# Mixture of experts and 16-head attention on one core: forty instead of thirty-six row gathers issued under the attention's last two sequences

### Which function is being tuned?

```python
def ffn(x, Wg, bg, W1, b1, W2, b2):            # 8 experts, the top 2 count
    probs = softmax(x @ Wg + bg)
    w, idx = top_k(probs, 2);  w = w / sum(w)
    comb = sum(one_hot(idx, 8) * w[..., None], axis=1)
    h = relu(einsum('nd,edh->enh', x, W1) + b1[:, None, :])      # 128 -> 256
    y = einsum('enh,ehd->end', h, W2) + b2[:, None, :]           # 256 -> 128
    return einsum('end,ne->nd', y, comb)

def attn(x):                                   # 16 heads of 8
    xh = x.reshape(16, 512, 16, 8);  xc = xh - mean(xh, axis=1)
    corr = softmax(einsum('bthd,bThd->bhtT', xc, xc))
    return einsum('bhtT,bThd->bthd', corr, xh)

x = x + 0.5 * ffn(layernorm(x), ...)
x = x + attn(layernorm(x))
x = x + 0.5 * ffn(layernorm(x), ...)
```

### What was edited?

The tables that say how many gathers are issued at each of the 16 pace points of sequences 14 and 15, and at each of the 8 expert steps of the four whole jobs. There are 20 in place of 18 in each of the two sequences, and the last whole job has 8 in place of 12. All 96 keep their order; the steps at which the rows are combined, scaled and added (`COMBINED`, `ADDED`) keep their places.

```diff
-COLLECTED = {14: (1, 1, 1, 1, 1, 1, 1, 2) * 2, 15: (1, 1, 1, 1, 1, 1, 1, 2) * 2}
+COLLECTED = {14: (1, 1, 1, 2) * 4, 15: (1, 1, 1, 2) * 4}
 COMBINED = {(14, 2): 0, (15, 0): 1, (15, 2): 2, (15, 3): 3}
-COLLECTS = [(2, 2, 2, 2, 2, 2, 2, 2)] * 3 + [(2, 2, 2, 2, 2, 2, 0, 0)]
+COLLECTS = [(2, 2, 2, 2, 2, 2, 2, 2)] * 3 + [(2, 2, 2, 2, 0, 0, 0, 0)]
 ADDED = {(0, 3): 8, (0, 4): 9, (0, 7): 10, (1, 0): 11, (1, 3): 12, (1, 4): 13, (1, 7): 14, (2, 0): 15,
          (2, 3): 16, (2, 4): 17, (2, 7): 18, (3, 0): 19, (3, 3): 20, (3, 4): 21}
```

### What did one profiled run look like?

The page is one execution under the profiler, slowest core; times in us unless marked ns, Lnnn a source line. Parts: engine busy times, 40 slices in busy tenths (PEclk is TensorE's granted clock), DMA queues, the critical chain, the costliest instruction groups (busy, mean ns, idle before and its releaser), DMA issues.

```text
span 1015.0 us, 20328 instructions
## 1 busy us (share of the span) xinstructions
PE 968.8 (95%) x6512; PEld 546.5 (54%) x6512; DVE 786.9 (78%) x2255; ACT 833.8 (82%) x1194; POOL 530.1 (52%) x623
## 2 busy tenths in 40 slices
PE   7899999999999899999999999999899999999896
PEld 5687777633323388863332333332588883257674
DVE  6899999867666799976777777778678774469996
ACT  4655553599999988889999999999899889976653
POOL 5546777743444504435776667776300005666775
PEclk8999999999999999999999999999999999999997
DMA  6533232000033135530111111171344431243353
GB/s 190 183 138 136 103 105 104 15 19 20 20 99 108 63 105 165 163 121 24 36 38 35 35 38 37 37 203 36 87 146 147 142 109 58 63 136 112 134 167 114
DMA packets 59821, 96.15 MB, mean 95 GB/s; under 512 B 9179, under 2 KB 30403, under 8 KB 59715
## 3 DMA queue, kind: packets, MB, share of 16 engines
q1 hardware_dynamic: 47568, 71.50, 21.4%
q0 software_dynamic: 10752, 22.04, 7.3%
q10 hardware_dynamic: 1396, 1.31, 0.4%
HBM read 56.36 MB, written 38.45 MB: 93 GB/s over the span
## 4 chain that ended last, share of the span: by engine, by line
PE 52%; ACT 22%; issue 12%; DVE 9%; DMA 2%; POOL 2%; SPq 1%; ACTq 0%; DVEq 0%; POOLq 0%
ACT probs L2006 13%; PE ps L1746 7%; ACT sums L2006 7%; PE ps L1731 3%; PE ps L720 3%; PE ps L736 3%; PE ps L1363 3%; PE ps L1364 3%; PE ps L741 3%; PE ps L722 3%; PE ps L1365 3%; PE ps L737 3%; PE ps L721 3%; PE ps L1349 2%; PE ps L1374 2%
## 5 line engine op out<-in xcount | busy, mean ns | idle before, releaser
L2006 ACT ACTIVATE probs<-ps 128x1024 f32<-128x1024 f32 x344 | 337.3, 1143 | 8.8 <-PE ps L1731 8.5
L1674 POOL DMA_INDIRECT sorted<-xn,slot x168 | 170.4, 1014 | 181.1 <-ACT probs L2006 65.8
L1686 POOL DMA_INDIRECT found<-tiles,home x168 | 166.8, 993 | 183.8 <-ACT sums L2006 127.4
L1746 PE MATMUL ps<-probs,value 128*32 128x512 f32 x1376 | 183.9, 606 | 2.9 <-ACT probs L2006 1.4
L2006 ACT ACTIVATE sums<-ps 128x1024 f32<-128x1024 f32 x168 | 175.2, 1146 | 1.6 <-PE ps L1731 1.4
L1176 ACT ACTIVATE high<-ps 128x512 fp32r<-128x512 f32 x176 | 101.8, 593 | 68.8 <-PE ps L722 66.6
L1731 PE MATMUL ps<-shared 32*128 32x512 f16 x1024 | 142.8, 385 | 7.9 <-ACT sums L2006 1.8
L995 DVE SCALAR_TENSOR_TENSOR low<-ps,high 128x512 fp32r<-128x512 f32 x176 | 112.6, 680 | 7.4 <-ACT high L1176 7.0
L1731 PEld LDWEIGHTS ps<-shared 32*128 32x128 f16 x1024 | 38.4, 91 | 141.4 <-ACT probs L2006 74.1
L1252 POOL TENSOR_TENSOR sums<-sums 128x512 f32<-128x512 f32 x59 | 76.9, 1303 | 58.9 <-DVE sums L1027 46.9
L1746 PE MATMUL ps<-sums,value 128*32 128x512 f32 x672 | 89.5, 604 | 0.1
(11 more groups left out here) (202 smaller groups left out, 1866.1 us busy)
## 6 DMA issues: line engine op xcount, KB each, us to landing
found<-sorted SPq DMA_DIRECT2D x56, 256.0 KB, 2.6
tiles<-sums SPq DMA_DIRECT2D x56, 256.0 KB
probs<-gates SPq DMA_DIRECT2D x24, 512.0 KB, 3.9
wide<-gates SPq DMA_DIRECT2D x20, 512.0 KB, 4.2
sorted<-zeros SPq DMA_DIRECT2D x16, 512.0 KB, 4.6
out<-X SPq DMA_DIRECT2D x15, 256.0 KB, 2.4
sorted<-xn,slot POOLq DMA_INDIRECT x168
found<-tiles,home POOLq DMA_INDIRECT x168
```

What stands on the lines that cost most here:

```text
L1674: nc.gpsimd.indirect_dma_start(sorted_rows[group_of(q)], bass.IndirectOffsetOnAxis(ap=slot[:, q % XNS, k, j:j + 1], axis=0), xn[:, rows_sl ...
L1686: nc.gpsimd.indirect_dma_start(found[:, q % 2, k, j, :], None, tile_rows[group_of(q)], bass.IndirectOffsetOnAxis(ap=home[:, q, k, j:j + 1] ...
L1746: ins = nc.tensor.matmul(ps[q * W:(q + 1) * W, MIX, :], value[:, s % 2, sd, j, m, q, :], ring[ring_at(g * UNITS + 2 * j + q // 2)][:, q % ...
L2006: nc.scalar.activation(ring[ring_at(n)], ps[:, score_banks(n), :], ACT.Exp, scale=SCORE).then_inc(sm["a_probs"], 1)
```

### How fast was the old version?

| what | value |
|---|---|
| time, median of 3 runs | 1017.19 us (1016.58 to 1018.21) |
| the profiled execution's own time | 1016.84 us |
| its span | 1015.0 us |
| PE busy | 968.8 us (95%) |
| ACT busy | 833.8 us (82%) |
| DVE busy | 786.9 us (78%) |
| POOL busy | 530.1 us (52%) |
| L1686 POOL, gathers of both groups | 168, mean 993 ns |
| L1573 ACT, scaling of gathered rows | 64, median 389 ns |

### What was expected?

It took PE and DVE to share the limit in the whole jobs, interrupted by late gathers. About 1.8 us in the middle and 3.4 at the end made 5.2: 1017.2 - 5.2 = 1012.0 us, range 1009.8 to 1015.4.

### Did it help?

The kernel now needs 0.56% less time.

The changed kernel takes 1011.41 us (median of 9 runs, 1009.65 to 1013.76), the kernel before 1017.26 us in the same comparison. The ratio is 0.9944, 95% interval 0.9934 to 0.9955: 5.9 us faster, 4.6 to 6.7 us by the interval. The profiled execution took 1010.79 us, with a span of 1009.0 us.

The account below looks back on a forecast made before the run.

Parts of the forecast that it names:

- Step one: Four whole jobs: PE and DVE share the limit; late gathers interrupt them, DVE waiting 4.9 us for ACT, PE 2.4 us.
- Step two: Before the first sum of the whole jobs: POOL stood idle 6.84 us, so the four extra gathers find room there.
- Step three: Whole jobs: gathers must still wait until their buffer's previous rows are added, so POOL gains less than 5 us.
- Step four: Last whole job: POOL's work shrinks by four gathers and stops trailing the end; no size of its own given.
- The sum: Whole jobs: about 1.8 us from the middle and about 3.4 us at the end, together 5.2 us.
- 1.8 us for the middle: Before the end: DVE's 1.7 us and PE's 2.4 us of waits go, overlapping, together about 1.8 us.
- DVE's other waits for ACT: Middle of the whole jobs: DVE's waits for ACT's scaling other than the longest go, 4.9 - 3.2 = 1.7 us.
- PE's 2.4 us: Middle of the whole jobs: PE's wait for the norm that ACT does behind a late gather goes, 2.4 us.
- 3.4 us for the end: End: 3.2 us of DVE's wait and its 0.6 before POOL's sum go, of which about 3.4 comes through.
- The other side: Whole jobs: full buffers stop POOL, its sums come late, 1 us in each of four jobs, 1021.2 us; slower 0.05.

### Why was the prediction right, and where its steps missed?

The prediction was 1012.0 us (1009.8 to 1015.4) and a gain of 5.2 us; the kernel took 1011.41 us against 1017.26.

**The cause of the gain.** Four gathers fewer stand in POOL's queue in the four whole jobs, and all gathers there are four places earlier in it. That does two things. Gathered rows have landed when ACT comes to scale them: its waits for rows fell from 17.1 to 7.0 us, DVE's waits for ACT from 4.9 to 0.5 us. And POOL still delivers its sums nearly in time: DVE waits 1.6 us for them, 0.6 before. DVE works almost without a gap from the first gates of the whole jobs to the last addition, so its own account is that of the time: of the 4.8 us that this stretch got shorter (90.7 to 85.9), 3.7 are idle time of DVE that is gone, and 1.0 are operations of DVE that took less time.

Both things are needed. With the scaling and adding put two expert steps later and the gathers left in place, the rows were ready too, but the kernel took 1016.21 us (ratio 0.9989, interval up to 1.0005): DVE waited 3.4 us for POOL's sums and 2.8 us for ACT, 2.4 of it for the last rows, in all no less than before. With four gathers moved from the last whole job into the third instead of out of the jobs, it took 1016.44 us (ratio 0.9987, up to 1.0007). With the four gathers moved out but the scaling two steps earlier, so that the slack is spent, it took 1021.81 us; of DVE's 13.8 us of waits for ACT there, an estimate of 6 us belongs to two places where gathers met other loads, and the 7.7 left are still more than the 4.9 before.

**Step one: a late gather is what interrupts PE and DVE, which share the limit.** Right for DVE, wrong for PE's part in the limit. In the kernel before, the chain that ended last went through a gather's data (3.03 us) at the worst place, where DVE waited 3.24 us; that wait is gone after. PE's wait for the norm, 2.38 us at 947.19, is a gather's work too, but while it lasted DVE lost only its own wait for ACT:

```profile
945.63 1.34 DVE L1582 TENSOR_TENSOR X<-X,found 128x512 f32<-128x512 f32 x1 [1.35 <-ACT found L1573]
...
946.90 0.74 DVE L1027 SCALAR_TENSOR_TENSOR sums<-ps,b2T,probs 128x512 f32<-128x512 f32 x1
...
947.19 0.66 PE L656 MATMUL ps<-K,xn 128*128 128x128 f32 x4 [2.38 <-ACT xn L618]
...
947.72 1.29 DVE L995 SCALAR_TENSOR_TENSOR low<-ps,high 128x512 fp32r<-128x512 f32 x2
```

The only wait of DVE for PE that the profile shows in the whole stretch is 0.24 us near its end.

**Step two: the extra gathers are free under the attention.** Right. POOL idled 6.84 us before its first sum of the whole jobs and idles 4.02 after. The sum came 0.6 us later, and so did the first gates (919.27 and 919.84 us), but the first of the 96 gathers already started 0.5 us later.

**Step three: POOL gains less than its 5.0 us of lead, as it must wait for buffers.** The waits came, 3.9 us in two of them for DVE's additions, which are not there before. That the gain stays under 5 us held only just behind the first of them, where a gather starts 2.4 us earlier than before (923.57 and 925.92). Behind the second it starts 5.2 us earlier, and the gathers from there to the end 3.9 to 9.1 us, the last one 6.4 us (998.28 and 1004.68).

**Step four: the last job's shorter list stops POOL from trailing the end.** This step failed. With that list at 12 again and the third job's at 12 the kernel took 1012.54 us (0.9947), the same as with the change (0.9944). With the change POOL did issue its last gather earlier, but ACT's wait before the last rows was 6.9 us before, 5.3 after and 7.35 in that run; DVE is busy with the last experts' sums meanwhile, so nearly nothing of the wait was on the path: the addition behind it waited 0.26 us in that run and not at all in the other two.

**The sum.** It named 1.8 us for the middle, from DVE's other waits for ACT (1.7 us) and PE's 2.4 us, and 3.4 us for the end. Its failed terms are PE's 2.4 us and the one it didn't have: that DVE's own operations change their length.

In the middle, from the first gates to the last addition before the last job's own steps (985.81 us before, 982.87 after), the gain was 3.5 us. Of these 1.2 are idle time of DVE, its share of the 1.7 named. The other 2.3 us are shorter work of DVE, which was in no term: three additions of gathered rows that took 1.34, 1.49 and 1.48 us take 0.68, one takes 1.24 in place of 0.67, and an operation of DVE's ranking (L926), which had taken 1.40 us, takes 0.42. PE's 2.4 us brought nothing of their own, as DVE had not waited for them.

The last job then gave 1.3 us and not 3.4. DVE's 3.24 us came through, but the wait for POOL's sum, which was to fall from 0.6 to nothing, rose to 1.6 us, and two of DVE's additions grew, from 0.68 to 1.26 and to 2.22 us, while one fell from 1.34 to 0.68. The two misses, +1.7 and -2.1, nearly cancel: 4.8 us in the trace against 5.2 predicted. That the sum comes so near is luck in this part; the waits for ACT, the mechanism it rests on, went as forecast (4.9 to 0.5 us). The timed difference of 5.9 us holds the 4.8 in its interval (4.6 to 6.7); the profile's 6.0 us are these 4.8, less 0.6 lost ahead of the stretch, and 1.8 that lie behind the last addition; the last section comes back to those.

**A rival that the prediction didn't name: TensorE's clock.** In the kernel before the granted clock fell to 0.50, the 1.2 GHz level, in the last job, after PE had waited 2.30 us at 999.25; in the changed kernel it stayed at 1.00 up to PE's last few products. Before, then changed (us, busy time of PE, weight loads, DVE, ACT and POOL, then granted clock, DMA share, GB/s):

```profile
1001.00:1007.00 6.00, 5.40 (x13) 3.65 (x12) 5.83 (x9) 0.00 (x0) 3.73 (x4) 0.50 0.60 193
...
997.00:1003.00 6.00, 3.33 (x12) 2.09 (x12) 5.82 (x10) 1.87 (x7) 1.92 (x2) 1.00 0.44 153
```

This explains little of the gain: DVE's only wait for PE there was 0.24 us before (at 1007.25) and is gone after.

**The other side.** The prediction's strongest way to a slower kernel, POOL stopped by full buffers and handing its sums over late, is real, and sets in one step further. With 44 gathers under the attention POOL stood 34.0 us before full buffers, DVE waited 26.1 us for sums, and the kernel took 1041.15 us. With 40, POOL stood only 3.9 us, and no wait of DVE can be put down to it: with four gathers put back from the third job to the last POOL stood as long before full buffers, and DVE waited for none of its sums. The 1 us per job that the prediction gave to this way would have been far too little once it sets in.

### What carries over to other kernels?

When transfers are issued from an engine's in-order queue that also carries sums for others, judge each table of places by two distances: from the last transfer of a batch to its first user, and from the first transfer to the release of its buffer. Moving transfers ahead paid here as long as the second distance was not used up by much: 38 took 1013.23 us, 40 took 1011.41 us, 44 took 1041.15 us against 1017 with 36; 42 was not run. And do the sum on the engine that has no gaps, here DVE, with its waits and with the length of its own operations; a wait of another engine that it does not pass on is worth nothing. A long wait at the very end, such as ACT's 7 us before the last rows, is no reason for a change as long as another engine is busy until after it.

### What did the runs show of the hardware?

**DVE's additions stretch beside POOL's sums.** An addition of two SBUF operands on DVE (L1582, 128x512 floats) takes 0.68 us. Where POOL's sum of the same size runs, it ends about 0.56 us after POOL's does. Before, in POOL's and DVE's timeline:

```profile
945.14 1.27 POOL L1252 TENSOR_TENSOR sums<-sums 128x512 f32<-128x512 f32 x1
...
945.63 1.34 DVE L1582 TENSOR_TENSOR X<-X,found 128x512 f32<-128x512 f32 x1 [1.35 <-ACT found L1573]
```

and in the changed kernel:

```profile
995.27 1.31 POOL L1252 TENSOR_TENSOR sums<-sums 128x512 f32<-128x512 f32 x1
...
994.92 2.22 DVE L1582 TENSOR_TENSOR X<-X,found 128x512 f32<-128x512 f32 x1
```

945.14 + 1.27 = 946.41 and 945.63 + 1.34 = 946.97; 995.27 + 1.31 = 996.58 and 994.92 + 2.22 = 997.14. With the additions two steps later none fell on a sum of POOL, and their longest was 0.69 us. Beside POOL's gathers they also take 0.68 us. DVE's 16 additions and two ranking operations (L926) of the whole jobs together took 16.6 us before and 15.4 after, so about 1.2 us of the gain comes by the places of these collisions: 2.6 us won up to the last job's own steps, 1.5 lost in it. Nothing in the tables aimed at them, so this part is luck of the places. The Trainium skill, in "SBUF — State Buffer", section "Who interferes with whom", says that a DVE instruction with two SBUF inputs contends with a GpSimd instruction that reads SBUF; these lines agree. The same section of the Trainium skill says that issue order decides who blocks. By the starts on record the second pair does not show this: the addition's starts 0.35 us before POOL's sum, whose 1.31 us are its usual length, and still ends after it.

**A gather's landing depends on what else the DMA carries.** From the issue of a job's last gather (64 KB) to ACT's start on it are 2.5 us at the end of the kernel before and 2.9 us at the end of the changed one (998.28 to 1001.13), and 5.4 us while the next job's gates are loaded at 317 GB/s (950.62 to 956.04, in the run with the scaling two steps earlier). The Trainium skill, in "DMA: Bandwidth & Descriptors", section "Anatomy of one DMA — SWDGE (gpsimd) path", gives a fit of 2.0 us and bytes over 436e3, an estimate of 2.15 us for 64 KB; the quiet cases are 0.4 and 0.7 us above it, the loaded one 3.3 us.

**The end of the span jumps by 1.9 us.** From the start of the last addition to the end of the span the profiles have 5.02 us (before), 3.21 (changed), 5.02, 3.15, 5.08, 3.16, 5.25 and 3.22 us in the order of the six experiments, though the instructions there are the same. In the kernel before, the DMA engines carried the last store's data from 1010.5 to 1012.5 us and the span ended at 1015.0; in the changed one they stopped by 1008.5 and it ended at 1009.0. What decides between the two is not known. The timed runs hint that it belongs to a kernel and not to one execution: the timed difference to the kernel before, by the ratio, lies 0.6 to 2.3 us below the difference of the stretches in the four kernels with the short end, and from 0.2 us below to 0.6 above in the three with the long one, though the intervals of the ratios are 2 to 4 us wide. If so, about 1 us of the 5.9 is this end and not the gathers; no run tests it. It moves single profiles by a third of this change's gain, and it is why the stretch between two marks was compared and not the span.
